# Attention over 128 sequences on one core: another order of the small tasks on ScalarE and VectorE

**Trace summary.** How to read it: one execution, slowest core, us unless ns; L and a number is a source line. 1 busy time by engine, 2 the same in 40 slices (tenths; PEclk the granted TensorE clock), 3 DMA queues, 4 the chain that set the end, 5 groups by cost and what they waited for, 6 DMA issues and landing times.

```text
span 2457.5 us, 60978 instructions
## 1 busy us (share of the span) xinstructions
PE 2271.6 (92%) x22688; PEld 2003.7 (82%) x22688; DVE 1832.8 (75%) x6545; ACT 1551.6 (63%) x5668; POOL 1149.4 (47%) x969
## 2 busy tenths in 40 slices
PE   6799999999999999999999999999999999999996
PEld 6688888888888888888888888888888888888885
DVE  3687787787787787787787777777777777777774
ACT  4656656656656656656656656657657657667653
POOL 0345455455455455455455455455455455454452
PEclk9899999999999999999999999999999999999998
DMA  5365565565565565565665665665665665665653
GB/s 180 115 194 168 166 193 167 168 193 164 170 194 162 172 194 159 175 194 156 178 190 155 182 179 162 187 186 152 189 180 156 192 181 153 193 177 157 194 162 107
DMA packets 168730, 423.67 MB, mean 172 GB/s; under 512 B 17776, under 2 KB 34160, under 8 KB 152048
## 3 DMA queue, kind: packets, MB, share of 16 engines
q1 hardware_dynamic: 168432, 419.76, 57.7%
HBM read 251.67 MB, written 168.03 MB: 171 GB/s over the span
## 4 chain that ended last, share of the span: by engine, by line
PE 51%; ACT 36%; DVE 11%; issue 1%; DMA 1%; SPq 0%; POOL 0%; POOLq 0%; DVEq 0%; ACTq 0%
ACT S L398 24%; PE B L724 16%; PE att L754 9%; PE A L686 8%; PE A L687 7%; PE A L688 7%; ACT aT_hi L486 6%; DVE yx_lo L500 5%; DVE k_lo L510 4%; ACT k_hi L388 4%; PE att L765 3%; ACT yx_hi L405 1%; DVE k_lo L513 0%; POOL S L330 0%; ACT k_hi L391 0%
## 5 line engine op out<-in xcount | busy, mean ns | idle before, releaser
L330 POOL TENSOR_TENSOR S<-S,rz 128x512 f32<-128x512 f32 x512 | 580.4, 1159 | 664.9 <-DVE rz L551 664.9
L398 ACT ACTIVATE S<-S,nmax 128x129 f32<-128x129 f32 x2048 | 794.4, 409 | 2.3 <-DVE nmax L547 2.2
L460 ACT ACTIVATE S<-att 128x1032 f32<-128x1032 f32 x256 | 266.1, 1039 | 688.6 <-PE att L754 688.6
L540 DVE CUSTOM_DVE_ANT_0 S<-S,maskb 128x129 f32<-128x129 f32 x2048 | 618.7, 368 | 77.6 <-POOL S L350 77.0
L350 POOL TENSOR_SCALAR_AFFINE_SELECT S<-S 128x1024 f32<-128x1024 f32 x256 | 291.1, 1137 | 608.9 <-ACT S L460 608.9
L558 DVE STREAM_TRANSPOSE pB<-S 128x2048 f32<-128x2048 f32 x128 | 295.9, 2311 | 201.0 <-POOL S L330 200.9
L398 ACT ACTIVATION_READ_ACCUMULATOR S<-S,nmax 128x1 f32 x2048 | 422.7, 206 | 0.0
L686 PE MATMUL A<-yx_hi,l_hi 128*128 128x256 f32 x1024 | 295.2, 288 | 109.2 <-DVE yx_lo L500 109.2
L686 PE MATMUL B<-xT_hi,w_hi 128*128 128x256 f32 x1024 | 294.7, 288 | 27.1 <-DVE xb L565 27.1
L686 PE MATMUL A<-xT_hi,w_hi 128*128 128x256 f32 x1024 | 296.0, 289 | 8.5 <-DVE w_lo L500 8.5
L686 PEld LDWEIGHTS A<-yx_hi,l_hi 128*128 128x128 f32 x1024 | 194.7, 190 | 120.9 <-issue 111.6
(11 more groups left out here) (95 smaller groups left out, 5458.0 us busy)
## 6 DMA issues: line engine op xcount, KB each, us to landing
p_blocks<-pB SPq DMA_DIRECT2D x512, 256.0 KB, 4.2
pT<-p_blocks SPq DMA_DIRECT2D x128, 1024.0 KB, 5.7
xT<-in_xt SPq DMA_DIRECT2D x64, 512.0 KB, 5.0
xin<-in_x SPq DMA_DIRECT2D x64, 512.0 KB, 5.5
vrow<-v_rows SPq DMA_DIRECT2D x64, 512.0 KB, 4.0
out<-xb SPq DMA_DIRECT2D x64, 512.0 KB, 8.4
maskb<-in_mask_Bx1x1xS_ff SPq DMA_DIRECT2D x64, 128.0 KB, 8.2
S<-in_L_cond_c_attn_w SPq DMA_DIRECT2D x2, 768.0 KB, 7.8
```

The source lines that it names most:

```text
L330: nc.gpsimd.tensor_tensor(s, s, rz[:, b, heads].unsqueeze(2).to_broadcast([P, HC, P]), ALU.mult).then_inc(norm_done, 1)
L398: last = nc.scalar.activation(S[b][:, h, :], S[b][:, h, :], ACT.Exp, bias=nmax[:, b, h:h + 1], accum_out=zsum[:, b, h:h + 1])
L460: nc.scalar.activation(S[n // 2][:, heads, :].rearrange("p (c j) k -> p j c k", c=2), scores[:, :, :, 0:KEYS], ACT.Copy, scale=QSCALE).the ...
L540: last = nc.vector.tensor_tensor_reduce(out=S[b][:, h, :], in0=S[b][:, h, :], in1=maskb[:, p.slot, b, :], scale=1.0, scalar=LOWEST, op0=AL ...
```

**Starting point.**

| what | value |
|---|---|
| profiled execution, its time / its span | 2459.3 us / 2457.5 us |
| TensorE matmuls (PE) busy | 2271.6 us, 92% |
| VectorE (DVE) / ScalarE (ACT) / GpSimd (POOL) busy | 1832.8 / 1551.6 / 1149.4 us |
| one exponential of a head (L398), ACT, x2048 | 409 ns mean |
| one normalize chunk (L330), POOL, x512 | 1159 ns mean |
| one block transpose (L558), DVE, x128 | 2311 ns mean |
| PE wait for `yx_lo` at the final map | 109.2 us in total, 64 times |
| PE wait for `xb` (residual) at q | 27.1 us in total, 60 times |

**Computes.**

```python
def attention(x, img):                                # x: 128 x 128 x 512
    q, k_word, v_word = split(x @ c_attn_w + c_attn_b, 3)
    k = concat([img @ uk_w.T + uk_b, k_word], axis=1) # 129 keys
    v = concat([img @ uv_w.T + uv_b, v_word], axis=1)
    scores = q @ k.T / sqrt(32)                       # for each of 16 heads
    scores = where(causal, scores, -10000.0) + mask
    a = softmax(scores) @ v
    return a @ c_proj_w + c_proj_b

def modulated(x, y):
    w = weight * y / sqrt(512)
    w = w * rsqrt(sum(w * w, axis=2) + 1e-8)
    return einsum('boi,bil->bol', w, x.reshape(b, 512, 128)).reshape(b, 128, 512)

x = x + attention(x, cond_1024)
x = x + modulated(x, cond_1024)
```

**Change tried.** ScalarE does 12 instead of 8 exponentials of b = 0 ahead of `aT_hi` of b = 0, and the last 4 ahead of `aT_hi` of b = 1. VectorE inverts the sums of b = 0 between its two `aT_lo` parts, takes v of b = 1 after the second of them, adds the residual of b = 1 ahead of the second inversion, makes `yx_lo` of b = 0 ahead of `k_lo`, and splits `q_lo` in two, with its first half ahead of the second block transpose. No instruction is added, taken away or resized.

```diff
-                exps(p, 0, range(0, 8))
+                exps(p, 0, range(0, 12))
                 if back:
                     keep_aT_hi(p.at(-1), 0)
-                exps(p, 0, range(8, 12))
+                exps(p, 0, range(12, H))
                 if back:
                     keep_aT_hi(p.at(-1), 1)
-                exps(p, 0, range(12, H))
                 exps(p, 1, range(H))
...
-            def keep_q_lo(p):
-
-                for c in range(NC):
-                    if c % 2 == 0:
-                        dve.wait_ge(qhi_done, p.count(2, c // 2 + 1))
+            def keep_q_lo(p, half):
+
+                dve.wait_ge(qhi_done, p.count(2, half + 1))
+                for c in range(2 * half, 2 * half + 2):
...
-                    if c % 2:
-                        last.then_inc(qlo_done, 1)
+                last.then_inc(qlo_done, 1)
...
                 keep_v(p, 0)
-                keep_v(p, 1)
                 if not back:
+                    keep_v(p, 1)
                     take_demod_sum()
                 if back:
                     keep_aT_lo(p.at(-1), 0)
+                invert_sum(p, 0)
+                if back:
                     keep_aT_lo(p.at(-1), 1)
-                invert_sum(p, 0)
-                if back:
+                    keep_v(p, 1)
                     first_residual(p.at(-1), 0)
                 transpose_blocks(p, 0)
+                if back:
+                    first_residual(p.at(-1), 1)
                 invert_sum(p, 1)
                 if back:
-                    first_residual(p.at(-1), 1)
+                    keep_yx_lo(p.at(-1), 0)
                 if ahead:
                     keep_k_lo(p.at(1))
                 if back:
-                    keep_yx_lo(p.at(-1), 0)
                     keep_yx_lo(p.at(-1), 1)
                 if not back:
                     invert_demod_root()
-                transpose_blocks(p, 1)
-                if ahead:
-                    keep_q_lo(p.at(1))
+                if ahead:
+                    keep_q_lo(p.at(1), 0)
+                if back:
+                    transpose_blocks(p, 1)
+                if ahead:
+                    keep_q_lo(p.at(1), 1)
+                if not back:
+                    transpose_blocks(p, 1)
                 if back:
                     demodulate(p.at(-1), A)
```

More of the change, by code:

```diff
@@ L599, in _ @@
             keep_k_lo(Pair(0))
-            keep_q_lo(Pair(0))
+            keep_q_lo(Pair(0), 0)
+            keep_q_lo(Pair(0), 1)
             dve.wait_ge(unit_done, VROW + 1)
@@ L645, in step @@
                     keep_aT_lo(p.at(-1), 0)
-                    keep_aT_lo(p.at(-1), 1)
                 invert_sum(p, 0)
                 if back:
+                    keep_aT_lo(p.at(-1), 1)
+                    keep_v(p, 1)
                     first_residual(p.at(-1), 0)
                 transpose_blocks(p, 0)
+                if back:
+                    first_residual(p.at(-1), 1)
                 invert_sum(p, 1)
                 if back:
-                    first_residual(p.at(-1), 1)
+                    keep_yx_lo(p.at(-1), 0)
                 if ahead:
```

**Predicted.** TensorE was taken to bound the loop, at 36.98 us a step with 34.89 of matmuls; some 62 steps at 2.0 us won are 124 us, 2460.7 - 124 = 2337 us, between 2322 and 2382.

**After the run.** New time over old: 0.9349, so faster.

After the change the kernel takes 2299.9 us (median of 8 runs, 2297.76 to 2301.86) against 2459.4 us before (median of 8). The ratio is 0.9349, with a 95% interval of 0.9339 to 0.9359: 159.5 us are gone, about 2.57 us in each of 62 steps. The profiled execution has a span of 2296.7 us.

The account below looks back on a forecast made before the run.

Parts of the forecast that it names:

- the path by which they go: ScalarE's 1.34 us wait filled, exponentials about 1.2 us earlier, second residual near 1229.9 instead of 1232.1, yx_lo 1234.4 instead of 1236.75.
- the other 2.09 us are two waits: TensorE's step beyond 34.89 us of matmuls: 0.46 for the residual ahead of q's second half, 1.63 for yx_lo; both go.
- the 124 of the sum: Whole loop: some 62 steps at 2.0 us won each make 124 us, taken from 2460.7.
- A slip of 0.5 us in the chain brings back some 15 us: Chain to yx_lo ahead of the final map: some 0.3 us to spare, so a 0.5 us slip costs some 15 us.
- the way to a slower end that the prediction named: VectorE and GpSimd's normalization stretch each other, second block transpose ends late, q_lo's half delays scores by over 2.09 us.
- the 2480 us that the prediction gave it: Kernel time if that slower way cost 0.3 us net in each step; slower had a chance of 0.03.
- The second q_lo half ends before the scores want it: End of a step: the second half of q_lo ends near 1239.2, the scores want it at about 1240.4.

**Why the prediction was wrong in size and right in cause.**

**The cause.** The gain of 159.5 us is TensorE's two waits in each step, the one for the residual ahead of the second half of q and the one for `yx_lo` ahead of the final map. Both went completely: from the first q product to the scores a step took 14.06 us (8.20 + 5.86) and now takes 11.48 (5.69 + 5.79); the rest of the step is the same to 0.01 us. The prediction named these two waits, and the path by which they go (ScalarE's idle time filled, earlier sums, earlier transposes, half of `yx_lo` done ahead of `k_lo`). It put the completion of `yx_lo` at 1234.4 us on the time axis of the kernel before; it came at 1234.0. That it was no later is in part luck: the second half of `yx_lo` took 0.68 us where the prediction had 1.07, and with 1.07 nothing would be left of the 0.37 us to spare.

**The step that failed: "the other 2.09 us are two waits".** A step took 36.98 us, and its matmuls counted as busy for 34.89. The prediction took that busy time as what is left when the waits go, and so 2.0 us a step (2.09, rounded down) and 2337 us. What was left is 34.40 us. The idle time fell by 130.0 us, near the 124 of the sum; but busy time fell as well, by 30.8 us, with the same matmuls. The rows of before show why, by starts instead of ends. TensorE's timeline at the two waits, the row that waited itself being left out:

```profile
1231.41 0.28 PE L688 MATMUL B<-xT_hi,w_lo 128*128 128x256 f32 x1
...
1232.38 0.28 PE L687 MATMUL B<-xT_lo,w_hi 128*128 128x256 f32 x1
...
1234.98 0.28 PE L688 MATMUL B<-xT_hi,w_lo 128*128 128x256 f32 x1
...
1237.08 0.28 PE L687 MATMUL A<-yx_lo,l_hi 128*128 128x256 f32 x1
```

In a full stream a product starts every 0.12 us though each is drawn 0.28 us long. Between the first pair of starts lie 0.97 us, where two products in a full stream take 0.24: 0.73 us lost, of which the profile calls 0.46 idle. Between the second pair lie 2.10 us: 1.86 lost, 1.63 called idle. The 0.27 + 0.23 = 0.50 us of emptying and refilling count as busy, and 62 steps make 31 us of them, which is the 30.8 us measured. Three other orders of the same tasks, in which both waits still occur (ScalarE's changes alone; VectorE's earlier residual and `yx_lo` alone; the whole change without the early sums), kept this time too: their matmuls are busy for 2270 to 2273 us. The Trainium skill's Perfetto Trace Analysis, in "Per-engine timelines", says that the profiler estimates the end of a TensorE instruction; the trace agrees, as products that start 0.12 us apart are each drawn 0.28 us long. So the term mis-sized is the gain of a step: 2.0 us forecast, 2.57 measured. The 30.8 us alone lead from 2337 to 2306, below the range's end of 2322; the other 6 are mostly that rounding.

**"A slip of 0.5 us in the chain brings back some 15 us" leaves out what lies beyond.** The margin was as thin as said (0.37 us of spare measured, 0.3 forecast). No run slipped by just 0.5 us, so that price itself is not tested, but further on the loss is a cliff. With one task, the first half of `yx_lo`, put back behind `k_lo`, the kernel took 2598.8 us, 299 us more than with the whole change and 5.7% more than before it. `yx_lo` then falls beside GpSimd's multiplies and bias add: its median rose from 680 to 1597 ns, its longest from 1530 to 2833. That is the way to a slower end that the prediction named, with VectorE and GpSimd stretching each other, but it strikes at `yx_lo`, not behind the second transpose, and far beyond the 2480 us that the prediction gave it. Behind it the granted clock falls as well (0.77 over the next map), which the prediction left out.

**"The second q_lo half ends before the scores want it" was right and not enough.** It ended 1.16 us ahead of the scores. But VectorE's list goes on behind it: with q_lo undivided behind the transpose the scores still waited for nothing, and the kernel took 2366.5 us, 67 more, because the tasks behind `q_lo` and then the row maxima came later, and the exponentials of the next step began 1.3 us later.

**No part alone does it.** ScalarE's order alone gave 2436.3 us, with the early reciprocal three times 2435.9 to 2447.9 and once 2576.2, VectorE's earlier residual and `yx_lo` alone 2422.4. The first reciprocal and ScalarE's order taken out of the whole change left 2420.2. The work ahead of the map needs early sums, so that yx of b = 1 is there in time, and an early half of `yx_lo`, so that only 0.68 us of it stands behind `k_lo`. The early reciprocal adds nothing without the early `yx_lo`, most likely through the same collision with GpSimd: the trace of its execution of 2576.2 us has waits for `yx_lo` near 1.4 us and of 3.6 us or more, as the kernel of 2598.8 us has them of 1.6 and 3.8, and both kernels make the sums early and `yx_lo` late. The three shorter executions have no trace, so this is not shown for them. The earlier residual of b = 1 and the later v of b = 1 were not taken out of the whole change by themselves.

**What to carry to other kernels.**

Take the price of a TensorE wait from the starts of the products on both sides of it, less their regular spacing: here each wait cost 0.23 to 0.30 us beyond its idle time, and one of 0.30 us showed no idle time at all. When a task is moved in an engine's list, follow everything behind it, into the next step too, and not only the one consumer that it feeds. Where VectorE and GpSimd work at the same time, a small change of order decides which of them waits; price the move from rows in which both run.

**What the runs showed of the hardware.**

VectorE and GpSimd hold each other up by whole instructions. The 128x512 subtraction that makes `yx_lo` took 0.68 us at the median after the change, and up to 2.83 us where it met GpSimd's 128x1024 bias add, which took 2.80 us; the 128x16 `nmax` took 0.17 us, or 0.98 where it began 0.15 us behind a causal select of 1.09 and ended 0.04 us behind its end. Two subtractions took 2.13 or 4.35 us in the same kernel, according to whether GpSimd's three multiplies stretched (3.56 us) or ran through (3.04 us). The Trainium skill's SBUF — State Buffer, in "SBUF: two separate sides", says that the port pair which the two engines share is an exclusive lock, held for a whole instruction, and that a VectorE operation with two SBUF inputs needs it against a GpSimd operation that reads SBUF; the 2.83 us of `yx_lo`, which has two such inputs, beside the bias add of 2.80 us agree.

In the kernel with the first half of `yx_lo` put back behind `k_lo`, after TensorE had idled 3.82 us the granted clock of the next 7.37 us was 0.77 of the full 2.4 GHz (so partly at 1.2 GHz); after an idle time of 1.60 us it was 1.00 over the next 5.93 us. In all of that trace, the 5.9 us behind each of the 45 long waits (3.67 to 4.98 us) had a granted clock of 0.51 to 0.75, and behind each of the 19 short ones (0.95 to 2.26 us) 1.00. So the long wait cost a second time: the map took 1.44 us more than behind the shorter one.
